# Attention operands loaded in two sets, each with its own semaphore

**Trace summary.** The page is one execution under the profiler, slowest core; times in us unless marked ns, Lnnn a source line. Parts: engine busy times, 40 slices in busy tenths (PEclk is TensorE's granted clock), DMA queues, the critical chain, the costliest instruction groups (busy, mean ns, idle before and its releaser), DMA issues. The chain is left out here.

```text
span 2389.0 us, 54209 instructions
## 1 busy us (share of the span) xinstructions
PE 2104.7 (88%) x21228; PEld 871.9 (36%) x21228; DVE 1629.6 (68%) x1962; ACT 1395.2 (58%) x1649; POOL 244.3 (10%) x256
## 2 busy tenths in 40 slices
PE   6996999499899999899769999999399999999785
PEld 3443444143333333333234444444133333333242
DVE  4555543588898898898744333331389998999797
ACT  3232221499898898898642313131199998999721
POOL 2241322000000000000022111110000000000033
PEclk9998999699999999999879999999799999999887
DMA  4655432422422413314142101000322323320132
GB/s 158 205 191 198 139 108 88 115 40 66 95 49 65 87 37 85 73 36 100 32 144 90 56 16 55 15 21 15 101 53 68 68 68 69 68 59 11 54 129 87
DMA packets 159454, 191.94 MB, mean 80 GB/s; under 512 B 19024, under 2 KB 121480, under 8 KB 158184
## 3 DMA queue, kind: packets, MB, share of 16 engines
q1 hardware_dynamic: 159232, 188.75, 28.4%
HBM read 117.15 MB, written 71.50 MB: 79 GB/s over the span
## 5 line engine op out<-in xcount | busy, mean ns | idle before, releaser
L980 ACT ACTIVATE att_pt<-att_sc 128x1024 f32<-128x1024 f32 (+1 forms) x1216 | 1096.7, 1033 | 78.4 <-PE att_sc L899 53.6
L1014 DVE TENSOR_TENSOR att_acc<-att_acc,att_pt 128x1024 f32<-128x1024 f32 (+3 forms) x816 | 891.4, 1154 | 2.1 <-ACT att_pt L980 2.1
L899 PE MATMUL att_sc<-keys_ctx_q,keys_ctx_k 97*32 97x512 f16 x8192 | 568.8, 389 | 82.5 <-DMA keys_ctx_q<-M 62.8
L922 PE MATMUL att_po<-att_pt,keys_ctx_v 128*32 128x512 f32 x4096 | 534.2, 596 | 0.0
L899 PEld LDWEIGHTS att_sc<-keys_ctx_q,keys_ctx_k 97*32 97x32 f16 x8192 | 205.8, 97 | 556.4 <-issue 265.9
L1014 DVE TENSOR_TENSOR att_acc<-att_pt 128x1024 f32<-128x1024 f32 (+1 forms) x96 | 109.2, 1177 | 117.3 <-ACT att_pt L980 117.2
L922 PEld LDWEIGHTS att_po<-att_pt,keys_ctx_v 128*32 128x32 f32 x4096 | 125.4, 111 | 156.2 <-issue 78.6
L1478 DVE TENSOR_TENSOR ffn_htl<-ffn_h,ffn_hth 128x512 f16<-128x512 f32 x64 | 48.6, 766 | 99.3 <-POOL ffn_hth L1409 99.3
L916 PE MATMUL att_pden<-att_pt,const_ones 128*32 128x512 f32 x832 | 107.7, 592 | 0.0
L1402 POOL TENSOR_TENSOR ffn_xa<-ffn_xa,ffn_bp 128x512 f32<-128x512 f32 x16 | 20.9, 1336 | 786.6 <-DMA ffn_b<-in_L_ffn_b_dram 786.2
L1483 DVE SCALAR_TENSOR_TENSOR ffn_tmp<-ffn_main,ffn_b 128x512 f32<-128x512 f32 x16 | 11.1, 692 | 130.4 <-PE ffn_main L160 130.4
(11 more groups left out here) (223 smaller groups left out, 2606.8 us busy)
## 6 DMA issues: line engine op xcount, KB each, us to landing
VC<-ctx_v SPq DMA_DIRECT2D x16, 1024.0 KB, 4.2
keys_ctx_k<-KH SPq DMA_DIRECT2D x128, 128.0 KB
keys_ctx_v<-VC SPq DMA_DIRECT2D x16, 1024.0 KB, 7.7
KH<-ctx_kh SPq DMA_DIRECT2D x16, 512.0 KB, 3.0
KL<-ctx_kl SPq DMA_DIRECT2D x16, 512.0 KB, 4.0
keys_ctx_q<-QH SPq DMA_DIRECT2D x64, 128.0 KB
keys_ctx_k<-KL SPq DMA_DIRECT2D x64, 128.0 KB
ffn_w<-in_L_ffn_W_dram SPq DMA_DIRECT2D x8, 1024.0 KB, 5.4
```

The costliest lines, as they stand in the source:

```text
L899: mm = pe.matmul(sc[keys, 2 * (u % SLOTS) + h, cut:CH], seg.k[:, head, kt * P + band * D:kt * P + (band + 1) * D], seg.q[:, head, q0 + cut ...
L922: mm = pe.matmul(po[part, cut:CH], seg.v[:, kt, part], exps(i)[:, h, cut:CH], start=first, stop=last, skip_group_check=True)
L980: act.activation(exps(i)[:, 2 * pair:2 * pair + 2, cut:CH], sc[:, 2 * (u % SLOTS):2 * (u % SLOTS) + 2, cut:CH], ACT.Exp, scale=EXP_SCALE). ...
L1014: dve.tensor_tensor(a[:, heads, cut:CH], other[:, heads, cut:CH], p[:, heads, cut:CH], ALU.add).then_inc(add_done, 1)
```

**Starting point.**

- time, median of 3 runs: 2391.65 us (2389.64 to 2397.66)
- the profiled execution: 2390.7 us
- its span: 2389.0 us
- TensorE busy: 2104.7 us (88%)
- VectorE busy: 1629.6 us (68%)
- ScalarE busy: 1395.2 us (58%)
- score matmuls with cross operands: 568.8 us busy, 8192 matmuls; 82.5 us idle before them, 62.8 of it until a shift-row DMA
- exponentials: 1096.7 us busy, 1216 instructions
- main DMA queue: 188.75 MB, 28.4% of the 16 engines' span

**Computes.**

```python
def _L0_xattn_ref(x, cross_input, ...):
    q, k, v = _heads(x @ Wq + bq), _heads(x @ Wk + bk), _heads(x @ Wv + bv)
    att = jnp.where(causal[None, None], jnp.einsum('bhqd,bhkd->bhqk', q, k) * scale, -jnp.inf)
    y = jnp.einsum('bhqk,bhkd->bhqd', jax.nn.softmax(att, axis=-1), v)
    qc, kc, vc = _heads(x @ Wcq + bcq), _heads(cross_input @ Wck + bck), _heads(cross_input @ Wcv + bcv)
    attc = jnp.einsum('bhqd,bhkd->bhqk', qc, kc) * scale
    y = y + jnp.einsum('bhqk,bhkd->bhqd', jax.nn.softmax(attc, axis=-1), vc)
    return y.transpose(0, 2, 1, 3).reshape(x.shape[0], T, C) @ Wp + bp

x = x + _L0_xattn_ref(_layernorm(x), ctx_512, ...)
x = x + _L0_ffn_ref(_layernorm(x), ...)
x = x + _L1_xattn_ref(_layernorm(x), ctx_512, ctx_512, ...)   # cross-attention alone
x = x + _L1_ffn_ref(_layernorm(x), L1_ffn_rhs)                # product of 8-bit rounded operands
```

**Modification.** Keys and queries in SBUF get the chunk of 512 as their outer dimension, so that several chunks go in one transfer. A segment's operands come in two sets: the first chunk of keys and queries with the shift row, and the other chunks; each set has a semaphore. Values go between them. The scores wait for the first set at the segment's start, and for the rest at the first step that touches it. In the first attention the cross segment's first set is issued as soon as the last scores with the old one are done, and values and rest when the last old values are done, with no lag of two steps. Own segments, and both segments of the second attention, keep the time of their load.

```diff
-        self.k = s.sb(f"{name}_k", [SK, HPG, keys], F16)
-        self.q = s.sb(f"{name}_q", [SK, HPG, T], F16)
+        self.k = s.sb(f"{name}_k", [SK, keys // CH, HPG, CH], F16)
+        self.q = s.sb(f"{name}_q", [SK, QC, HPG, CH], F16)
...
-            for buf, part, chunks in ((self.k, kpart, KC), (self.q, scr[qpart][z], QC)):
-                for c in range(chunks):
-                    src = part.rearrange("g c (h d) n -> (g c) d h n", d=D)[bass.ds(n * chunks + c, 1)]
-                    dmas.append((buf[rows, :, c * CH:(c + 1) * CH], src.rearrange("c d h n -> (c d) h n")))
-        for dst, src in dmas:
-            sp.dma_start(dst, src).then_inc(self.loaded, 16)
...
+    OPERANDS = 16 * 6
+
+    def load_part(self, sp, scr, n, first):
+
+        kh, kl, _, _, z = self.source
         for row, kpart, qpart in ((0, kh, "QH"), (1, kl, "QH"), (2, kh, "QL")):
             rows = slice(row * D, (row + 1) * D)
+            for buf, part, chunks in ((self.k, kpart, self.kt * P // CH), (self.q, scr[qpart][z], QC)):
+                a, b = (0, 1) if first else (1, chunks)
+                src = part.rearrange("g c (h d) n -> (g c) d h n", d=D)[bass.ds(n * chunks + a, b - a)]
+                sp.dma_start(buf[rows, a:b].rearrange("d c h n -> d (c h) n"), src.rearrange("c d h n -> d (c h) n")
+                             ).then_inc(self.first_loaded if first else self.rest_loaded, 16)
+
+    def load_values(self, sp, n):
...
+    def load_operands(self, sp, scr, n):
+
+        self.load_part(sp, scr, n, True)
+        self.load_values(sp, n)
+        self.load_part(sp, scr, n, False)
...
                 def load(seg, n, turn):
                     end = max(i for i, x in enumerate(steps) if x[0] is seg) + 1
+                    if with_self and not seg.causal:
+                        wait_alone(sp, s.sp_passed, qk_done, turn * U - U + 2 * end)
+                        seg.load_part(sp, scr, n, True)
+                        seg.load_shifts(sp, n)
+                        wait_alone(sp, s.sp_passed, pv_done, turn * S + end)
+                        seg.load_values(sp, n)
+                        seg.load_part(sp, scr, n, False)
+                        return
                     wait_alone(sp, s.sp_passed, pv_done, turn * S + end + LAG_LOADED)
                     seg.load_operands(sp, scr, n)
                     seg.load_shifts(sp, n)
...
-                        pe.wait_ge(seg.loaded, (n + 1) * seg.loads)
+                        pe.wait_ge(seg.first_loaded, (n + 1) * (Segment.OPERANDS + 16))
                         if priming:
                             pe.wait_ge(seg.row_set, 16)
+                    if pair == 0 and (chunks[chunk][1], kt) == ((1, 0) if seg.causal else (0, TT)):
+                        pe.wait_ge(seg.rest_loaded, (n + 1) * Segment.OPERANDS)
```

More of the change, by code:

```diff
@@ L32 @@
 SHIFT_MAX = 60000.0
-SHIFT_ROW = 512
 BOUND_MAX = 40.0
@@ L359, in shift_rows @@
         root = s.sb("root", [P, N, B * T], F32)
-        key_row = s.sb("key_row", [1, 1, SHIFT_ROW], F16)
+        key_row = s.sb("key_row", [1, 1, CH], F16)
         top = s.sb("top_bound", [P, N], F32)
@@ L406, in _ @@
                 for seg in segments:
-                    sp.dma_start(seg.k[SROW:SK].rearrange("r h (a n) -> r (h a) n", n=SHIFT_ROW),
-                                 key_row[:].to_broadcast([1, HPG * seg.kt * P // SHIFT_ROW, SHIFT_ROW])).then_inc(seg.row_set, 16)
+                    sp.dma_start(seg.k[SROW:SK].rearrange("r c h n -> r (c h) n"),
+                                 key_row[:].to_broadcast([1, HPG * seg.kt * P // CH, CH])).then_inc(seg.row_set, 16)
                 segments[0].load_operands(sp, scr, segments[0].sub)
@@ L461, in body @@
                     with pe.Fori(0, TURNS) as n:
-                        pe.wait_ge(seg.loaded, (n + 1) * (seg.loads - 16))
+                        pe.wait_ge(seg.first_loaded, (n + 1) * Segment.OPERANDS)
+                        pe.wait_ge(seg.rest_loaded, (n + 1) * Segment.OPERANDS)
                         for u, (h, qt, kc) in enumerate(tiles_):
                             pe.wait_ge(read, n * NT + u + 1)
-                            pe.matmul(sc[:, u % 4, :], seg.q[0:SROW, h, qt * P:(qt + 1) * P], seg.k[0:SROW, h, kc * CH:(kc + 1) * CH],
+                            pe.matmul(sc[:, u % 4, :], seg.q[0:SROW, qt // TT, h, qt % TT * P:(qt % TT + 1) * P], seg.k[0:SROW, kc, h, :],
                                       start=True, stop=True).then_inc(mm_done, 1)
@@ L723, in __init__ @@
         self.sub, self.per_turn = sub, per_turn
-        self.k = s.sb(f"{name}_k", [SK, HPG, keys], F16)
-        self.q = s.sb(f"{name}_q", [SK, HPG, T], F16)
+        self.k = s.sb(f"{name}_k", [SK, keys // CH, HPG, CH], F16)
+        self.q = s.sb(f"{name}_q", [SK, QC, HPG, CH], F16)
         self.v = s.sb(f"{name}_v", [P, self.kt, P], F32)
[L727 to L735, removed]
+        self.first_loaded, self.rest_loaded, self.v_loaded, self.row_set = s.sems(
+            f"{name}_first_loaded {name}_rest_loaded {name}_v_loaded {name}_row_set")
@@ L742, in load_operands @@
-        for dst, src in dmas:
-            sp.dma_start(dst, src).then_inc(self.loaded, 16)
-        self.loads = 16 * (len(dmas) + 1)
-        sp.dma_start(self.v[:].rearrange("p (k t) c -> p k (t c)", t=TT),
-                     v.rearrange("g k p t c -> (g k) p (t c)")[bass.ds(n * KC, KC)].rearrange("k p n -> p k n")).then_inc(self.v_loaded, 16)
+            for buf, part, chunks in ((self.k, kpart, self.kt * P // CH), (self.q, scr[qpart][z], QC)):
[3 more added lines that the diff above has]
+                             ).then_inc(self.first_loaded if first else self.rest_loaded, 16)
@@ L748, in load_shifts @@
+    def load_values(self, sp, n):
+        KC = self.kt * P // CH
+        sp.dma_start(self.v[:].rearrange("p (k t) c -> p k (t c)", t=TT),
+                     self.source[2].rearrange("g k p t c -> (g k) p (t c)")[bass.ds(n * KC, KC)].rearrange("k p n -> p k n")).then_inc(self.v_loaded, 16)
+    def load_operands(self, sp, scr, n):
+        self.load_part(sp, scr, n, True)
+        self.load_values(sp, n)
+        self.load_part(sp, scr, n, False)
     def load_shifts(self, sp, n):
-        sp.dma_start(self.q[SROW:SK], self.source[3].rearrange("g b h t -> (g b) h t")[bass.ds(n, 1)]).then_inc(self.loaded, 16)
+        sp.dma_start(self.q[SROW:SK], self.source[3].rearrange("g b h (c n) -> (g b) c h n", n=CH)[bass.ds(n, 1)]).then_inc(self.first_loaded, 16)
@@ L889, in scores @@
                     if u // 2 == chunks[chunk][2] and chunks[chunk][1] == 0 and pair == 0:
-                        pe.wait_ge(seg.loaded, (n + 1) * seg.loads)
+                        pe.wait_ge(seg.first_loaded, (n + 1) * (Segment.OPERANDS + 16))
                         if priming:
                             pe.wait_ge(seg.row_set, 16)
+                    if pair == 0 and (chunks[chunk][1], kt) == ((1, 0) if seg.causal else (0, TT)):
+                        pe.wait_ge(seg.rest_loaded, (n + 1) * Segment.OPERANDS)
                     pe.wait_ge(exp_done, n * U + slot_need(u))
-                    q0 = chunks[chunk][1] * CH
+                    qc = chunks[chunk][1]
                     for h in range(2):
@@ L898, in scores @@
                             keys = slice(band * D, (band + 1) * D)
-                            mm = pe.matmul(sc[keys, 2 * (u % SLOTS) + h, cut:CH], seg.k[:, head, kt * P + band * D:kt * P + (band + 1) * D],
-                                           seg.q[:, head, q0 + cut:q0 + CH], start=True, stop=not masked, skip_group_check=masked)
+                            mm = pe.matmul(sc[keys, 2 * (u % SLOTS) + h, cut:CH], seg.k[:, kt // TT, head, kt % TT * P + band * D:kt % TT * P + (band + 1) * D],
+                                           seg.q[:, qc, head, cut:CH], start=True, stop=not masked, skip_group_check=masked)
                         for band in range(P // D if masked else 0):
```

**Forecast.** TensorE waits for the shift row at seven boundaries, 22.6 us in all, and ScalarE is busy 61.49 of 63 us in the cross stretch. Counting 21 us saved and nothing for the second attention or first loads gave 2370 us, range 2361 to 2381.

**After the run.** Faster: a run takes 0.58% less time than it did.

The changed kernel takes 2378.69 us (median of 6 runs, 2373.83 to 2383.62), the one before 2393.31 us in the same session: 14.6 us less, ratio 0.9942 with a 95% interval of 0.9924 to 0.9959. The profiled execution after took 2373.83 us, its span is 2372.1 us.

What follows compares the result with a forecast made beforehand.

Steps and rivals of the forecast that it cites:

- The path of the load: First attention's turn boundary: first set out from about 604.5 us, values and rest from about 610, landing near 623 to 626.
- the way to a slower kernel that the forecast named: Larger transfers take 37 us from 610, tile five waits some 13 us per boundary: about 2460 us; slower had chance 0.05.
- the gaps behind the boundary: Idle gaps after the first attention's turn boundaries; they may stay, with no size of their own given.
- The 21 us counted for the waits alone: Seven boundaries of the first attention: shift-row waits of 22.6 us go, counted as 21 because ScalarE keeps some idle time.

**Why the prediction was nearly right, and where it was too high.**

**What made the kernel faster.** The forecast was 2370 us (2361 to 2381); the kernel took 2378.69 us, against 2393.31 us before. The main cause is the one that was named: at each of the seven turn boundaries of the first attention TensorE waited for the shift row of the next cross queries, the last of a turn's transfers, 22.6 us in all. With the load issued behind the last old scores those waits are gone, none of the seven is left in the trace. That it is the time of the issue, and not the two sets or the fewer transfers, was shown both ways: the kernel before with the early issue alone took 2375.47 us (ratio 0.9918, 0.9890 to 0.9946), and the changed kernel with the early issue taken out took 2404.43 us (ratio 1.0041, 1.0017 to 1.0066), with the wait back at all seven boundaries.

**The path of the load was read rightly.** It was forecast that the first set goes out at about 604.5 us and the rest at about 610. They went out at 604.93 and 610.70 us. At the second boundary, near 631 us, the cross scores then started 0.50 us behind the own ones instead of 3.28 us. The larger transfers were no slower, so the way to a slower kernel that the forecast named, values and rest landing some 13 us late, did not come about; nor were they faster: with the load at its old time they took the same 16.6 us from the first issue to the scores.

**What was mis-sized.** The forecast took the wait away at all seven boundaries, 22.6 us, and counted 21 of them; of the gaps behind the boundary it said that they may stay, and gave them no price. The wait went, but the seven turns (from ScalarE's copy of a turn's first output to that of the next) became only 17.2 us shorter, and the kernel 14.6 us. The gaps behind the boundary did not merely stay, they came to cost more. At five of the seven boundaries TensorE jumps back to the start of its loop and stands still for about 2.9 us; that was in the trace of before as an idle stretch of 2.82 us and was not priced. In the changed kernel the clock then falls to its lower level, 1.2 GHz, for 3.4 us at four of the five and for about twice that at one (mean granted clock 0.79 and 0.58 over 8 us). At the second boundary the fall comes about a microsecond after TensorE has begun again: eight matmuls take 1.95 us instead of 1.04, and ScalarE, which sets the pace of the cross stretch (busy 61.49 of 63 us in one of them before), idles 2.34 us where it idled 0.64 before. Before the change the clock fell behind the wait for the shift row instead, at boundaries 3 to 7, in the end of the own segment, and was at 1.00 behind six of the seven boundaries; at the fourth and fifth the jump's idle stretch was then only 1.44 and 1.39 us long, against 3.25 and 3.23 us in the changed kernel. So at the boundaries with a jump the change in part exchanged the wait for a costlier jump. With a jump, the five turns shrank by 2.1 us on average (91.7 to 89.6 us); without one, by 2.8 and 3.8 us.

That this is the cause was shown by writing TensorE's turns out, so that there is no jump. The changed kernel then took 2352.12 us, each of the seven turns took 85.9 to 86.0 us and the granted clock stayed at 1.00. The kernel before, written out the same way, took 2376.16 us. Between these two the change is worth 24.0 us, and 26.0 us in the seven turns. Writing out saved the seven turns 18.0 us in the changed kernel (619.99 to 602.01 us) and 9.2 us in the kernel before (637.17 to 628.00 us): the jumps came to cost 8.8 us more with the change, and that is what is missing between 26.0 and 17.2 us.

**What came out by luck.** The 21 us counted for the waits alone were a little too many, too. In the kernel before, written out, two turns have no fall of the clock behind the wait, and the waits of 3.2 and 3.3 us lengthen them by 2.6 and 2.7 us; seven such waits make an estimated 18.7 us. The rest of the 26.0 us goes with the falls of the clock behind the other five waits, which the forecast didn't price either. So two terms that it left out, of some 7 us one way and 8.8 us the other, nearly cancelled.

**What stays open.** How the 3.6 us that a jump costs on average in the changed kernel (89.6 less 86.0 us) divide between the idle stretch and the clock behind it was not tried apart; at the second boundary ScalarE idles 0.70 us at the first and 2.34 us at the second. The kernel before gives an estimate: its second boundary has the jump's idle stretch, 2.82 us, but no fall of the clock, and the turn took 90.20 us against 88.83 us at the first boundary, which has neither, so 1.4 us for the idle stretch. The profiles differ by 16.9 us and the medians by 14.6 us, with an interval of about 4 us to either side. Outside the seven turns the two profiles differ as well, by +2.8 us ahead of them, -5.8 us between them and the second attention, and +3.2 us in the second attention (525.0 to 528.2 us), for which the forecast counted nothing; these nearly cancel, and whether the change makes them is not shown. With the turns of the first attention written out the second one, its source unaltered, took 519.2 us in the changed kernel and 518.5 us in the one before; why is open, but it enters both alike.

**What to carry to other kernels.**

A load that is late by 3 us is mended by the time of its issue: find the last reader of each buffer and issue behind that one, not behind the last reader of a whole set; cutting the transfers differently gained nothing here. When such a wait is priced, read what follows it in the next few microseconds too: an idle stretch that the wait was hiding, or a drop of the clock that used to fall beside it, comes to the front when the wait goes. The long loop body on TensorE had a price per jump here, 1.8 us before the change (9.2 us for five jumps) and 3.6 us after it; where an idle stretch comes at some iterations and not at the first and last ones, which stand outside the loop, look at the jump.

**What the hardware showed beyond that.**

**The jump back.** At the second boundary of the changed kernel TensorE idles from about 631.8 to 634.72 us, behind the last matmuls of the loop body. In the window from 632 to 636 us the only transfers of the core are two of its instruction queue (packets, MB, share of the engines):

```profile
q8 instruction: 2, 0.03, 3.6%
```

The Trainium skill's page "Runtime: NRT & Kernel Launch", section "Instruction fetch mechanics", says that a taken branch to a target outside the fetched window makes the sequencer fetch the target's block first, a stall. The trace agrees in part: the idle stretch of 2.89 us stands at the jump, one of the two transfers moves inside it, at about 632.2 us, and with the turns written out the stretch is gone and the program has 157 transfers on that queue instead of 168. But the other moves only at about 635.2 us, when TensorE is running again, and what fills the 2.4 us between the first one and the next matmul, the fetch or the loop's own bookkeeping, no run here shows. At the five jumps of the changed kernel the stretch was 2.88 to 3.25 us long.

**Idle time and clock.** In the changed kernel each of the five jumps was followed by a stretch at half clock, and boundaries 1 and 7, with at most 0.6 us of idle time, by none. In the kernel before with its turns written out, where the only long idle stretches are waits of 3 to 4 us for the shift row, the matmuls behind five of the seven run slower, up to 1.93 us for sixteen instead of 1.04; in the changed kernel with its turns written out, with neither jump nor wait, the clock held at 1.00 for all of 602 us. Not every idle stretch was followed by a fall: the second boundary of the kernel before had two, of 3.28 and 2.82 us, and a clock of 1.00 behind both. Where it fell, the idle stretch cost more than its length: in the written-out kernel before, waits of 3.1 to 3.9 us behind which it fell lengthened their turns by 3.6 to 4.8 us, and the two of 3.2 and 3.3 us behind which it held by 2.6 and 2.7 us.
